# Turn 54 of four gather walks goes to GpSimd alone, and TensorE makes 39 instead of 26 columns in each GAT walk

## The chip, the core and the metric

One core of a Trainium2 chip runs the whole program in one launch. Its engines are TensorE (PE, with its weight loads PEld), VectorE (DVE), ScalarE (ACT), GpSimd (POOL) and SyncE (SP), each with an instruction stream of its own, and they meet at semaphores. The metric is the device time of one execution in microseconds (us), as the median of several runs.

## The reference

Four graph layers run one after the other on 6250 nodes with 128 features and 100,000 edges that are sorted by destination. After each layer comes a residual sum and a layer norm. Cut to what matters here:

```python
# L0: edge-gated sum
theta = x[dst] - x[src]
w = sigmoid(relu(theta @ W1 + b1) @ W2 + b2)
agg = segment_sum(w * theta, dst)
# L1: like a GAT, with source and destination exchanged (edge_row = src)
# L2: edge attention
scores = sum(q[src] * k[dst], -1) / sqrt(16) + edge_attr @ We + be
attn = softmax of scores over the edges of one dst
agg = segment_sum(v[src] * attn, dst)
# L3: two GAT layers, 4 heads of 32
e = leaky_relu(alpha_src[src] + alpha_dst[dst], 0.2)
alpha = softmax of e over the edges of one dst
out = segment_sum(h[src] * alpha, dst) + b
```

In all of them a row of a node table has to be fetched for the source of each edge, `h[src]`, and summed over the edges of one destination.

## The kernel before, in words

The program has phases `ph` 0 to 5. Phases 0 and 2 to 4 end in a *walk* over all edges: walk 0 is L0, walk 2 is the attention layer, and walks 3 and 4 are the two GAT layers. (Phase 1 sorts the edges by source and does its pass over them without gathers.) The 100,352 edge places lie as 128 partitions of 784 columns. A walk has 56 *turns* (`NG`) of 14 columns (`B`). One column of a turn is one gather: an indirect DMA on POOL that fetches 128 table rows, one for each partition (L814). A row has 256 f32 in walk 0, 264 in walk 2 and 136 in walks 3 and 4 (`GW`).

The gathers of a turn go into one of two halves of the tile `rows` (`row_slot`). POOL fills one half while VectorE works on the other, and before it fills a half again it waits on `rows_used` until VectorE has read it (in walk 0 ScalarE). VectorE waits for the 14 columns (`rows_landed`) and computes the scores of the turn. ScalarE takes their exponentials (L1355), VectorE multiplies the rows by them and runs the sum along the edges, and ScalarE saves the sums of the turn to memory (L1374). In walks 3 and 4 the running sum is one scan in PSUM (L2235), ScalarE then copies it out (L1368) and writes the gates of the next turn (L1310). In walks 0 and 2 SP loads a tile `dstf` for each turn (L669).

Two devices take columns away from POOL.

- **Side turn.** Turn 54 (`SIDE`) has a tile of its own (`side_tile`). In walk 0, SP fetches 10 of its 14 columns by single-row copies. In walk 2, SP fetches 10 and ScalarE 4. In walks 3 and 4, SP fetches 12. A single-row copy loads one node number from `src` into a register and issues one DMA for one row of the table (SP L621, ScalarE L1320). So there are 128 copies for each column. SP does its share between the `dstf` loads in walks 0 and 2 and all at once in walks 3 and 4. ScalarE does its share in walk 2 at the end of each of the first 52 turns: 2 or 3 partitions, 8 or 12 copies. POOL fetches what is left (L806): 4 columns, none, and 2.
- **Marked turns.** In walks 3 and 4, the last column of a marked turn is made by TensorE from the table in SBUF (`aux`). Before the change these are the odd turns from 3 to 53, 26 in each walk. VectorE builds a diagonal matrix of the 128 wanted node numbers (`ask_marked`, L1419). TensorE spreads them to all partitions (L1045), VectorE subtracts its own row number and compares with the first node of each of 49 blocks, in 7 compares of 7 blocks (`mark_nodes`, 128x896 each, L1415), and TensorE multiplies the 49 resulting matrices with the 49 blocks of the table (L1051). ScalarE copies the 136 sums into the half of `rows` (`keep_marked`, L1332 and L1334), and VectorE waits for that copy (`marked_out`) ahead of the marked turn. The compares of a marked turn are made in two parts, 4 after the scan of two turns earlier and 3 after the scan of the turn before. The compares rotate through 4 tiles (`marks`), and TensorE may start on a target only after the sums of the one before have been copied out.

ScalarE's loop body, where the copies of walk 2 stand behind the save of the sums and so ahead of the next turn's exponentials:

```python
act.dma_start(states[ph]..., sums[...]).then_inc(sums_saved[s], 16)   # L1374
if marked(ph, g + 1):
    keep_marked(g + 1)
if ph == 2 and g < SIDE - 2:
    side_rows(range(g * P // (SIDE - 2), (g + 1) * P // (SIDE - 2)))
```

Of the kernel before, what the change touches and what calls it, by code (L numbers as in the profile page):

```python
# [7 lines left out]
ALU = mybir.AluOpType  # L8
# [5 lines left out]
D = 128  # L14
# [21 lines left out]
SIDE_COLS = {0: 10, 2: 10, 3: 12, 4: 12}  # L36
ACT_COLS = {0: 0, 2: 4, 3: 0, 4: 0}
# [30 lines left out]
def build(nc, a, out):  # L68
    with ExitStack() as ctx:
# [189 lines left out]
        columns = wt[:, :, :].rearrange("p s b -> p (s b)")  # L259
# [16 lines left out]
        marked_rows = psA[:, 2560:2696]  # L276
        wanted_by_all = psA[:, 3072:3072 + P]
        apart = psA[:, 3072 + P:3072 + 2 * P]
# [182 lines left out]
        def marked(ph, g):  # L461

            return ph >= 3 and 3 <= g < NG and row_slot(ph, g) == 1

        def marked_turns(ph, g=NG):

            return sum(marked(q, k) for q in TURN if q < ph for k in range(NG)) + sum(marked(ph, k) for k in range(g))
# [10 lines left out]
        def side_gathered_at(ph):  # L478

            return 16 * sum(B - n - ACT_COLS[q] for q, n in SIDE_COLS.items() if q <= ph)  # L480

# [215 lines left out]
        def _(pool):  # L697
# [52 lines left out]
            for ph in range(6):  # L750
# [42 lines left out]
                else:  # L793
# [8 lines left out]
                    for g in range(NG):  # L802
                        s = row_slot(ph, g)
                        if s is None:
                            for j in range(SIDE_COLS[ph] + ACT_COLS[ph], B):
# [24 lines left out]
        def _(pe):  # L830
# [91 lines left out]
            for ph in range(5):  # L922
# [115 lines left out]
                def marked_columns():  # L1038
# [4 lines left out]
                    for n in range(marked_turns(ph, 0), marked_turns(ph)):  # L1043
                        pe.wait_ge(marks_made, (KG + 1) * n + 1)
                        pe.matmul(wanted_by_all, ones[:, :], wanted, start=True, stop=True).then_inc(marks_read, 1)  # L1045
                        pe.wait_ge(marked_out, n)
                        for q in range(KG):
                            pe.wait_ge(marks_made, (KG + 1) * n + q + 2)
                            for b in range(KB):
                                k = q * KB + b  # L1050
                                m = pe.matmul(marked_rows, marks[(KG * n + q) % NM][:, b, :], aux[:, k, :], start=k == 0, stop=k == NB - 1)  # L1051
                            m.then_inc(marks_read, 1)
# [27 lines left out]
        def _(act):  # L1080
# [87 lines left out]
            numbers_of = [act.alloc_register(f"act_row{j}") for j in range(B)]  # L1168
# [4 lines left out]
            for ph in range(6):  # L1173
# [139 lines left out]
                def side_rows(parts):  # L1313

                    w, lo, n = GW[ph], SIDE_COLS[ph], ACT_COLS[ph]
                    for p in parts:
                        act.load(numbers_of[0:n], src[p:p + 1, SIDE * B + lo:SIDE * B + lo + n])
                        for j in range(n):
                            node = act.snap(numbers_of[j])
                            act.dma_start(side_tile[ph][p:p + 1, (lo + j) * w:(lo + j + 1) * w], table[ph][bass.ds(node, 1), :]).then_inc(side_landed[ph], 16)  # L1320

                if ph == 2:
                    act.wait_ge(src_in, 48)
                    act.wait_ge(tab_saved, 16 * KG * TURN[ph])

                def keep_marked(t):

                    n = marked_turns(ph, t)
                    row = turn_rows(ph, t)[:, B - 1, :]
                    act.wait_ge(marks_read, (KG + 1) * (n + 1))  # L1330
                    act.wait_ge(rows_used, free_at(ph, t))
                    act.activation(row[:, 0:132].rearrange("p (h d) -> p h d", h=4)[:, :, 0:32],  # L1332
                                   marked_rows[:, 0:D].rearrange("p (h d) -> p h d", h=4), ACT.Copy)
                    act.activation(row[:, 132:136], marked_rows[:, 132:136], ACT.Copy).then_inc(marked_out, 1)  # L1334
# [5 lines left out]
                for it in range(IT if ph != 1 else 0):  # L1340
                    for s in range(2):
# [36 lines left out]
                        if ph == 2 and g < SIDE - 2:  # L1378
                            side_rows(range(g * P // (SIDE - 2), (g + 1) * P // (SIDE - 2)))
# [14 lines left out]
        def _(dve):  # L1394
# [512 lines left out]
            for ph in range(6):  # L1907
# [329 lines left out]
                def marks_open():  # L2237
# [4 lines left out]
                    link(dve.tensor_copy(columns[:, 0:IT], src[:, :].rearrange("p (i b) -> p i b", b=2 * B)[:, :, 2 * B - 1]))  # L2242

                def ask_marked(t):

                    ts(wanted, ident[:, :], columns[:, t // 2:t // 2 + 1], ALU.mult).then_inc(marks_made, 1)

                def mark_nodes(t, parts):
# [203 lines left out]
```

## Time and profile before

| what | us |
|---|---|
| median of 3 runs | 6648.43 (6647.48 to 6648.61) |
| the profiled execution, its own time | 6639.15 |
| its span, first to last instruction | 6637.4 |
| POOL busy in the span | 4196.1 (63%) |
| VectorE busy | 5061.8 (76%) |
| TensorE busy | 2101.9 (32%) |
| ScalarE busy | 1344.0 (20%) |

The profile's busy times leave out the issuing of DMAs, register loads and waiting for semaphores. An engine that spends its time on those looks idle in that table. In the profile walk 0 lies between about 220 and 1242 us of the span, walk 2 between 3052 and 4228, walk 3 between 4490 and 5436 and walk 4 between 5587 and 6532.

### The profile page before, as it was taken

Reading aid. Unit: us, or ns where it says so; the run is one execution under the profiler, and the core shown is the slowest. Engines: PE = TensorE matmul, PEld = TensorE weight load, DVE = VectorE, ACT = ScalarE, POOL = GpSimd, SP = SyncE. Lnnn points to the kernel's source line nnn. Section 1 sums busy time; section 2 is a strip of 40 time slices with the busy share of each in tenths; the row PEclk is TensorE's granted clock in tenths of the full one; section 3 lists DMA queues with packets and bytes.
Section 4 is the critical chain, followed back from the end, with each engine's and each line's share of the span. In section 5 each row is a group of like instructions: output and inputs, shape, how many; then the busy total and the mean of one; then the engine's idle time right before and its main releaser. Section 6 shows DMA issues by size and latency. Waiting matters only on the chain. (4 is left out here: it accounts for less than half of the span.)

```text
span 6637.4 us, 66896 instructions
## 1 busy us (share of the span) xinstructions
PE 2101.9 (32%) x13249; PEld 1923.6 (29%) x13249; DVE 5061.8 (76%) x9945; ACT 1344.0 (20%) x3452; POOL 4196.1 (63%) x4345
## 2 busy tenths in 40 slices
PE   7100000245555534331000000373444432444451
PEld 6100000135454433331000000253444431444441
DVE  7778888799999969986677777676766664666666
ACT  0122222211111114421000000252222221222223
POOL 1777777657777750046666666337777767777775
PEclk9555555555555555555555555686777765777775
DMA  9766666334444447845555555213334432344443
GB/s 383 212 212 204 204 207 210 110 110 133 137 133 135 132 149 293 296 141 171 181 189 187 189 189 187 84 27 111 114 114 116 116 100 75 111 116 116 116 116 88
DMA packets 347841, 1031.28 MB, mean 155 GB/s; under 512 B 104870, under 2 KB 173826, under 8 KB 339999
## 3 DMA queue, kind: packets, MB, share of 16 engines
q0 software_dynamic: 163168, 393.18, 21.2%
q1 hardware_dynamic: 127906, 346.70, 15.2%
q10 hardware_dynamic: 56348, 287.12, 11.6%
q14 instruction: 315, 2.57, 0.1%
q8 instruction: 104, 1.70, 0.1%
HBM read 599.35 MB, written 427.39 MB: 155 GB/s over the span
## 5 line engine op out<-in xcount | busy, mean ns | idle before, releaser
L814 POOL DMA_INDIRECT rows<-table,src x3028 | 2884.4, 953 | 1109.2 <-issue 912.9
L727 POOL DMA_INDIRECT by_src<-ebuf,place x784 | 767.1, 978 | 274.9 <-issue 238.7
L1426 DVE SCALAR_TENSOR_TENSOR psA<-psA,cont,dstf 128x128 f32<-128x128 f32 (+1 forms) x2349 | 836.7, 356 | 48.2 <-ACT ebuf L1133 27.4
L1051 PE MATMUL psA<-aux,ebuf 128*128 128x136 f32 x3822 | 637.8, 340 | 700.1 <-DVE ebuf L1415 700.1
L1051 PEld LDWEIGHTS psA<-aux,ebuf 128*128 128x128 f32 x3822 | 617.3, 247 | 714.5 <-issue 421.9
L912 PE MATMUL psA<-attr,sums 128*128 128x49 f32 x1568 | 406.0, 403 | 470.9 <-DVE attr L1605 470.9
L1426 DVE SCALAR_TENSOR_TENSOR sums<-sums,cont,psA 128x128 f32<-128x128 f32 (+1 forms) x1512 | 519.3, 343 | 30.1 <-ACT psA L1349 29.1
L912 PEld LDWEIGHTS psA<-attr,sums 128*128 128x128 f32 x1568 | 396.9, 326 | 477.0 <-DVE attr L1605 477.0
L2235 DVE TENSOR_TENSOR_SCAN psA<-rows,psA 128x1980 f32<-128x1980 f32 x112 | 480.0, 4286 | 3.9
L1415 DVE TENSOR_TENSOR sc<-rows,ebuf 128x56 f32<-128x56 f32 x110 | 27.8, 253 | 506.4 <-ACT rows L1334 273.8
L1066 PE MATMUL psA<-dstf,ones 128*128 128x512 f32 x10 | 9.9, 1113 | 1262.0 <-DVE dstf L2392 1262.0
L1066 PEld LDWEIGHTS psA<-dstf,ones 128*128 128x128 f32 x10 | 2.7, 317 | 1263.6 <-issue 1263.6
L884 PE MATMUL psA<-msg,ebuf 128*128 128x49 bf16 x588 | 63.5, 276 | 951.5 <-DVE msg L1415 951.5
L1355 ACT ACTIVATE psA<-df 128x60 f32<-128x60 f32 (+1 forms) x168 | 40.4, 241 | 1575.6 <-issue 1059.3
L821 POOL DMA_INDIRECT fixr<-states,fixi x5 | 4.7, 945 | 549.8 <-DMA states<-sums 473.2
L1415 DVE TENSOR_TENSOR psA<-rows,psA 128x1848 f32<-128x1848 f32 (+1 forms) x165 | 346.5, 2100 | 0.1
L1368 ACT ACTIVATE sums<-psA 128x1848 f32<-128x1848 f32 x112 | 191.5, 1710 | 709.9 <-DVE psA L2235 709.9
L884 PEld LDWEIGHTS psA<-msg,ebuf 128*128 128x128 bf16 x588 | 54.4, 144 | 960.4 <-DVE msg L1415 960.4
L738 POOL DMA_INDIRECT sums<-states,nidx x245 | 256.5, 1047 | 81.1 <-issue 72.2
L746 POOL DMA_INDIRECT spread_wide<-rows,nidx x147 | 157.8, 1074 | 216.3 <-DMA spread_wide<-sums 144.2
L1051 PE MATMUL psA<-aux,attr 128*128 128x136 f32 x1274 | 218.8, 338 | 225.9 <-DVE attr L1415 225.9
L1415 DVE TENSOR_TENSOR ebuf<-psA,indeg 128x896 f32<-128x896 f32 x273 | 284.9, 1083 | 2.7
(376 smaller groups left out, 6676.9 us busy)
## 6 DMA issues: line engine op xcount, KB each, us to landing
dstf<-spread_wide SPq DMA_DIRECT2D x168, 924.0 KB
states<-sums ACTq DMA_DIRECT2D x150, 952.0 KB, 3.7
rows<-by_src SPq DMA_DIRECT2D x55, 1035.0 KB, 5.1
states<-sums ACTq DMA_DIRECT2D x56, 1008.0 KB
spread_wide<-sums SPq DMA_DIRECT2D x56, 924.0 KB, 25.1
states<-sums ACTq DMA_DIRECT2D x56, 903.0 KB
msg<-table SPq DMA_DIRECT2D x3072, 0.5 KB
rows<-table,src POOLq DMA_INDIRECT x3028
```

The source lines that it names most:

```text
L727: pool.indirect_dma_start(by_src[:, :], bass.IndirectOffsetOnAxis(ap=place[:, s, j:j + 1], axis=0), payload[:, s, j, :], None).then_inc(so ...
L738: pool.indirect_dma_start(nrows[g % NS][:, b * w:(b + 1) * w], None, states[ph - 1][:, :], bass.IndirectOffsetOnAxis(ap=nidx[:, order, k:k ...
L746: pool.indirect_dma_start(spread[ph][:, :], bass.IndirectOffsetOnAxis(ap=nidx[:, 1, k:k + 1], axis=0), zslot(ph, g)[:, b * ZW[ph]:(b + 1) ...
L814: pool.indirect_dma_start(rows[:, at:at + GW[ph]], None, table[ph][:, :], bass.IndirectOffsetOnAxis(ap=src[:, g * B + j:g * B + j + 1], ax ...
L884: m = pe.matmul(cells, hotS[:, :, j], hotSH[:, :, j], start=False, stop=True, skip_group_check=True)
L912: pe.matmul(t, hotT[s][:, j, :], cell[:, :, j], start=True, stop=False)
L1051: m = pe.matmul(marked_rows, marks[(KG * n + q) % NM][:, b, :], aux[:, k, :], start=k == 0, stop=k == NB - 1)
L1355: act.activation((chain_exq if ph >= 3 else exq)[:, 0:n], df[:, 0:n], ACT.Exp).then_inc(weights_ready, 1)
L1368: act.activation(S3[:, :, 0:F], chain_msg.rearrange("p (f b) -> p b f", b=B + 1)[:, 1:B + 1, :], ACT.Copy).then_inc(states_turned, 1)
L1415: return dve.tensor_tensor(o_, a_, b_, op)
L1426: return dve.scalar_tensor_tensor(o_, a_, s_, b_, op0, op1)
L2235: tell(dve.tensor_tensor_scan(chain_msg, chain_gate, chain_msg, 0.0, ALU.mult, ALU.add), su)
```

## The change

The single-row copies are removed in all four walks: `SIDE_COLS` is empty, `ACT_COLS` is gone, `row_slot` has no side turn any more, and POOL gathers turn 54 into `rows` like any other. The loops that issued the copies in SP's stream (`side_open`, `side_rows`) are never entered, ScalarE's are deleted.

In walks 3 and 4, TensorE makes the last column of 39 turns, those from 3 to 53 whose number modulo 4 is not 2. The 273 compares (39 times 7) are no longer tied to two certain turns: after the scan of turn `g` VectorE makes the compares up to number 21(g+1)/4, some 5.25 in each turn, from turn 0 to 51. The request for the next target is sent at the fifth compare of a target (`ASK_AT = 4`), and the first ahead of turn 0. TensorE's sums alternate between two places in PSUM (`marked_rows`), so that it may start on a target when the one two before has been copied out.

Gathers of POOL in one walk: 774 before and 784 after in walk 0, 770 and 784 in walk 2, 746 and 745 in walks 3 and 4.

```diff
 SIDE = 54
-SIDE_COLS = {0: 10, 2: 10, 3: 12, 4: 12}
-ACT_COLS = {0: 0, 2: 4, 3: 0, 4: 0}
+SIDE_COLS = {}
...
-        marked_rows = psA[:, 2560:2696]
+        marked_rows = [psA[:, 2560:2696], psA[:, 3584:3720]]
         wanted_by_all = psA[:, 3072:3072 + P]
-        apart = psA[:, 3072 + P:3072 + 2 * P]
+        apart = psA[:, 2048 + P:2048 + 2 * P]
...
-            return ph >= 3 and 3 <= g < NG and row_slot(ph, g) == 1
+            return ph >= 3 and 3 <= g < SIDE and g % 4 != 2
+        MARKED = sum(marked(3, k) for k in range(NG))
+        CHUNKS = MARKED * KG
+        ASK_AT = 4
+        def asked_at(ph, n):
+            return (KG + 1) * (MARKED * (ph - 3) + n) + 1 - (KG - ASK_AT if n else 0)
+        def made_at(ph, n, q):
+            return (KG + 1) * (MARKED * (ph - 3) + n) + q + 2 + int(q >= ASK_AT and n < MARKED - 1)
+        def chunks_by(g):
+            return min(CHUNKS, -(-21 * (g + 1) // 4))
...
+                    spread_wanted(0)
+                    for n in range(MARKED):
+                        if n >= 2:
+                            pe.wait_ge(marked_out, MARKED * (ph - 3) + n - 1)
                         for q in range(KG):
-                            pe.wait_ge(marks_made, (KG + 1) * n + q + 2)
+                            if q == ASK_AT and n < MARKED - 1:
+                                spread_wanted(n + 1)
+                            pe.wait_ge(marks_made, made_at(ph, n, q))
...
-                        if ph == 2 and g < SIDE - 2:
-                            side_rows(range(g * P // (SIDE - 2), (g + 1) * P // (SIDE - 2)))
...
+                def mark_nodes(i):
+                    n, q = i // KG, i % KG
+                    if q == ASK_AT and n < MARKED - 1:
+                        ask_marked(n + 1)
+                    if q == 0:
+                        dve.wait_ge(marks_read, asked_at(ph, n))
+                        if n:
+                            dve.wait_ge(marks_made, made_at(ph, n - 1, KG - 1))
                         link(ts(apart, wanted_by_all, own_row, ALU.subtract))
+                    if i >= NM:
+                        dve.wait_ge(marks_read, made_at(ph, (i - NM) // KG, (i - NM) % KG))
+                    tt(marks[i % NM], apart.unsqueeze(1).to_broadcast([P, KB, P]),
+                       first_of[:, q * KB:(q + 1) * KB].unsqueeze(2).to_broadcast([P, KB, P]), ALU.is_equal).then_inc(marks_made, 1)
...
-                                if marked(ph, g + 2):
-                                    mark_nodes(g + 2, range(0, 4))
-                                if marked(ph, g + 1):
-                                    mark_nodes(g + 1, range(4, KG))
+                                for i in range(chunks_by(g - 1), chunks_by(g)):
+                                    mark_nodes(i)
```

## Rows read from the trace of the kernel before

**Rows 1.** Page, part 4: the chain that ended last, shares by line.
```profile
POOL rows L814 20%; POOL sums L738 2%; PE psA L962 1%; DVE psA L2235 1%; POOL spread_slim L746 1%; PE psA L974 0%; DVE rows L1415 0%; DVE psA L1415 0%; PE psA L833 0%; PE psA L949 0%; PE psA L1051 0%; PE psA L938 0%; ACT rows L1177 0%; DVE small L1702 0%; ACT rows L1201 0%
```

**Rows 2.** Waits, walk 2 (2950 to 4230 us): total us, times, longest.
```profile
ACT psA L1355 <- issue: 1052.1, 52, 22.6
DVE fixr L1415 <- ACT psA L1355: 288.9, 56, 7.9
...
POOL rows L814 <- DVE psA L1415: 190.9, 50, 6.2
```

**Rows 3.** Timeline, one turn of walk 2: start, us, engine, instruction, [idle before].
```profile
3722.35 7.76 ACTq L1320 DMA_DIRECT2D aux<-table  x12
...
3730.57 0.29 DVE L1415 TENSOR_TENSOR fixr<-sums,psA 128x136 f32<-128x136 f32 x1 [6.49 <-ACT psA L1355]
```

**Rows 4.** Timeline, first gathers and last turns of walk 2.
```profile
3052.59 0.97 POOL L814 DMA_INDIRECT rows<-table,src  x1 [0.31 <-issue]
...
3068.87 0.95 POOL L814 DMA_INDIRECT rows<-table,src  x1 [0.30 <-issue]
...
3071.94 2.02 DVE L1415 TENSOR_TENSOR rows<-rows,psA 128x1792 f32<-128x1792 f32 x1 [9.43 <-DMA rows<-table,src]
...
3092.62 0.95 POOL L814 DMA_INDIRECT rows<-table,src  x1 [0.30 <-issue]
...
4198.02 2.02 DVE L1415 TENSOR_TENSOR aux<-aux,psA 128x1792 f32<-128x1792 f32 x1
...
4213.98 2.02 DVE L1415 TENSOR_TENSOR rows<-rows,psA 128x1792 f32<-128x1792 f32 x1
...
4220.00 0.29 DVE L1415 TENSOR_TENSOR fixr<-sums,psA 128x136 f32<-128x136 f32 x1 [0.44 <-ACT psA L1355]
...
4227.87 1.22 DVE L2392 TENSOR_TENSOR dstf<-ident,sums 128x1024 f32<-128x1024 f32 x1
```

**Rows 5.** Timeline, VectorE at the start of turns 53 and 54 of walk 0.
```profile
1193.81 2.02 DVE L1415 TENSOR_TENSOR rows<-psA,rows 128x1792 f32<-128x1792 f32 x1 [1.30 <-DMA rows<-table,src]
...
1210.55 2.02 DVE L1415 TENSOR_TENSOR ebuf<-psA,ebuf 128x1792 f32<-128x1792 f32 x1
```

**Rows 6.** Waits of POOL in walk 3 (4480 to 5440 us).
```profile
POOL rows L814 <- issue: 226.8, 744, 0.3
```

**Rows 7.** Timeline, a turn of walk 3 between two others.
```profile
4910.50 2.09 DVE L1415 TENSOR_TENSOR ebuf<-psA,indeg 128x896 f32<-128x896 f32 x2
...
4911.21 0.94 POOL L814 DMA_INDIRECT rows<-table,src  x1 [0.30 <-issue]
...
4918.71 0.26 DVE L1415 TENSOR_TENSOR sc<-rows,ebuf 128x56 f32<-128x56 f32 x1 [4.12 <-DMA rows<-table,src]
...
4920.45 0.30 DVE L1415 TENSOR_TENSOR psA<-sums,psA 128x132 f32<-128x132 f32 x1 [0.34 <-ACT psA L1355]
...
4927.09 1.71 ACT L1368 ACTIVATE sums<-psA 128x1848 f32<-128x1848 f32 x1 [6.33 <-DVE psA L2235]
```

**Rows 8.** TensorE in walk 3: a first request and one later burst (timeline).
```profile
4520.62 0.77 PE L1045 MATMUL psA<-digits,ones 128*128 128x128 f32 x2 [45.12 <-DVE digits L1419]
...
4843.82 3.51 PE L1051 MATMUL psA<-aux,attr 128*128 128x136 f32 x14 [10.21 <-DVE attr L1415]
4847.13 5.42 PE L1051 MATMUL psA<-aux,ebuf 128*128 128x136 f32 x42
```

**Rows 9.** Windows of that burst: stretch, us, PE busy (records), granted clock, DMA share, GB/s.
```profile
4843.00:4847.00 4.00, 3.18 (x14) 0.50 0.70 245
4847.00:4853.00 6.00, 5.54 (x44) 0.92 0.35 95
```

**Rows 10.** Timeline, the last gather and the last turn of walk 3.
```profile
5423.18 0.94 POOL L814 DMA_INDIRECT rows<-table,src  x1 [0.30 <-issue]
...
5425.79 0.25 DVE L1415 TENSOR_TENSOR sc<-rows,ebuf 128x56 f32<-128x56 f32 x1
...
5429.68 0.30 DVE L1415 TENSOR_TENSOR psA<-sums,psA 128x132 f32<-128x132 f32 x1 [2.50 <-ACT psA L1355]
```

## What the change should do to the time

> **What bounds the kernel now.** I read the chain that ended last first [rows 1]: its largest item by far is L814, POOL's gathers. So each walk is asked one question: does POOL ever wait in it? For that I read POOL's waits by walk, and where there is none, a gather more or less is its full pitch. In walk 3 all of POOL's idle time is its own issuing, 226.8 us before 744 gathers or 0.30 each, and it waits for nobody [rows 6]. One gather is 0.94 and 0.30 [rows 7], so 1.25 us, and the walk is gathers in a row. Walk 4 is the same program. Walk 0 is nearly so: at the start of turn 53 VectorE had waited 1.30 us for gathers [rows 5].
>
> Walk 2 is the other case. POOL waits 190.9 us there, in 50 places, for VectorE to free a half of the tile [rows 2]. VectorE in its turn waits 288.9 us in 56 turns for ScalarE's exponentials, and these come late by "issue": ScalarE was doing something that the profile doesn't count as busy, for 1052.1 us before 52 of them [rows 2]. The timeline names it. In one turn ScalarE issued 12 single-row copies in 7.76 us, and VectorE stood idle for 6.49 us until the exponential behind them was done [rows 3]. The last turns, for which ScalarE has no copies, show the same wait at 0.44 us [rows 4]. So walk 2 is bound by DMA issue on ScalarE, through VectorE.
>
> **Walk 2, part by part.** *Removed:* ScalarE's 512 copies. Of VectorE's 288.9 us, 56 times 0.44 or 24.6 us stay as the plain way to ScalarE and back, and 264 us go. What is late next? VectorE alone takes 15.96 us for a turn, from 4198.02 to 4213.98 with no copy in the way [rows 4]. POOL takes 32 gathers in 40.03 us, from 3052.59 to 3092.62, which is 1.251 each or 17.5 us for 14 [rows 4]. So POOL becomes the bound, and part of the 264 us turns into VectorE's waiting for gathers, 1.55 us a turn. *Added:* POOL's 14 gathers of turn 54.
>
> The new end: first gather at 3052.59; the 784th starts 783 times 1.251 or 979.5 us later, at 4032.1; it is usable 3.07 us after its start, as in turn 0 (3068.87 to 3071.94); the last turn takes 13.89 us (4213.98 to 4227.87). That ends walk 2 at 4049.1 instead of 4227.87 [rows 4]: **178.8 us less**. The other way round: 264 us less 55 turns of 1.55 us gives 179.
>
> POOL needs its half free about 14 us after a turn lands. VectorE frees it some 8.4 us into the turn: 4213.98 to 4220.00, and the product behind it, which is about as long as the 2.02 us operation there [rows 4]. Hence no new wait there. The faster turn asks the DMA engines for more per us. I take the pitch to hold at 1.251. Its other end is walk 0's turn: VectorE's 16.74 us, which include no wait (1193.81 to 1210.55), and the 1.30 us of waiting, 18.0 us in all [rows 5]. That would cost 56 times 0.5 or 28 us.
>
> The copies of SP in walk 2 (and 0) stand between its tile loads, and no wait of VectorE is put down to those loads within the turns; their removal is counted as nothing.
>
> **Walk 0.** POOL gathers 10 columns more, 12.5 us, but the side turn never saved that much: its turn 54 started 16.74 us after turn 53, as soon as VectorE was free, and turn 55 likewise [rows 5]. At POOL's pace both come 18.0 us after the one before. **2.5 us more.**
>
> **Walks 3 and 4, the ends.** 745 gathers instead of 746: 1.25 us less each. And at the end of walk 3 turn 55 followed turn 54 so closely that ScalarE was still at work on 54: VectorE waited 2.50 us for the exponential [rows 10] where 0.34 is usual [rows 7], 2.16 us. With turn 54 gathered by POOL, turn 55 lands a whole turn later and finds ScalarE free. The last gather, 1.25 us earlier, lands about when turn 55 began before (5423.18 to 5425.79, [rows 10]) less that, so both count: 3.4 us each, **6.8 us less** for two walks.
>
> **Walks 3 and 4, the stream.** This part is costed at nothing, and the cover is POOL's pitch. Four turns have 56 columns, 3 of them TensorE's: 53 gathers, 66.2 us. Against that:
> - *VectorE.* One turn from its first operation to the end of the scan is 8.38 us (4918.71 to 4927.09), two compares take 2.09 [rows 7]. Four turns: 33.5 us, 21 compares 21.9, and 3 requests and 3 subtractions, which are 128 elements against a compare's 896 and which I put at 0.4 each: 57.8. Slack 8.4 us in four turns.
> - *TensorE.* After a pause its clock was granted at 0.50, 1.2 GHz, and the 14 records of one compare took 3.51 us; the next 42 took 5.42, 1.81 for 14, with 0.92 granted, so mostly 2.4 GHz [rows 8, 9]. Of 5.25 compares in a turn I take one at 3.51 and 4.25 at 1.81, with a request: 11.6 of 16.6 us.
> - *The new waits.* TensorE waits until the target before last has been copied out; behind it in its queue are only the compares' products. VectorE may run 4 tiles ahead, 4.2 us of compares. The copy comes after ScalarE's 1.71 us copy of the sums [rows 7] and its gates, the same number of elements: about 3.9 us after the scan, less than the 4 tiles. If VectorE does wait, behind it are the next turn's scores, and POOL hears of it only when 8.4 us per four turns are used up. From both sides: nothing, to nothing.
>
> Here a rule of the skill speaks against the change. First the row: a gather at 4911.21 took its usual 0.94 us while two compares ran, from 4910.50 for 2.09 us [rows 7]. The Trainium skill, "SBUF — State Buffer", section "Who interferes with whom", says that VectorE and GpSimd share a port pair, and that a VectorE instruction in a two-port mode, or one with two SBUF inputs against a GpSimd instruction that reads SBUF, shuts the other out until it is over. The compare takes one input from PSUM, and by that exception the trace agrees; if the rule held for the compare as well, the time would be rival 3's.
>
> **The sum.** -178.8 + 2.5 - 6.8 = -183 us. Against the profiled execution's 6639.15 that is 6456. The median is 9.3 us above it, which I leave as it is: 6648.4 - 183 = **6465 us**. Within 0.2%, 13 us, is about what a measurement of this kernel can't tell from no change.
>
> **The rivals.**
> 1. *Walk 2 goes at walk 0's pitch*, by transfers or by operations that slow a gather: 28 us of the gain are lost, **6493**. For it: walk 0's turns. Against it: 32 gathers at 1.251 in this walk with copies running beside them.
> 2. *TensorE stays at 1.2 GHz in walks 3 and 4* and takes POOL's place. The place is the product of each compare, the price 3.51 us for 14 records: 273 of them 958 us, 39 requests at 0.77 [rows 8] 30 more. The stream begins when turn 0 is done (17.5 of gathers, 2.6 to land, 8.4) and three turns follow it, some 33 us: 1050 us where the walk takes 946 (its first gather at 4490 to 5436). Twice 104 us turn -183 into +25: **6673, slower**. It decides from a mean of about 3.1 us. Against it: the records after the first 14 ran at 1.8 after pauses as long as those to come; for it: pauses stay.
> 3. *The compares shut POOL out.* 13 more targets, 91 more compares in each walk, at up to 1.05 us: 191 us, **6656, no change**. The gather in rows 7 speaks against it.
> 4. *The copies cost nothing*, as something else makes the exponential late: then walk 2 stays, and **6644** is left. The 0.44 us of the last turns speak against it.
>
> **How the numbers follow.** Forecast 0.80, its own range 6450 to 6480: landings may quicken without the copies, and the 9.3 us may shrink with them; a few us of pitch stand on the other side. Rival 1: 0.11. Better than 6450: 0.02. Rival 2: 0.03. Rivals 3 and 4: 0.02 each. So the range is 6450 to 6493. Faster 0.93 (forecast, rival 1, better), same 0.04, slower 0.03.
>
> **What would show it.** In walk 2, VectorE's wait for the exponential at 0.44 us in every turn, POOL without waits for VectorE, VectorE waiting about 1.5 us a turn for gathers, and a walk of 997 us instead of 1175. In walk 0 turn 54 lands 18 us behind 53. In walks 3 and 4 the pitch of 1.25 us from end to end, with VectorE's idle time in four turns down to some 8 us. I am wrong if POOL shows waits in walks 3 and 4 (rivals 2 and 3), or if in walk 2 the wait for the exponential stays.

## The result and the profile after

The changed kernel takes 6469.68 us (median; 6467.87 to 6475.87) where the kernel before took 6647.28 (6639.28 to 6648.76) on the same chip: a ratio of 0.9736, with a 95% interval of 0.9726 to 0.9747. It is faster, by 177.6 us, where 183 were forecast. From trace to trace it is 6639.15 - 6467.30 = 171.9 us. The two numbers differ because the profiled execution of the kernel before lay some 8 us under its own median, and that of the kernel after 2.4 us.

The page of the kernel after, part 1 (busy us, share of the span, instructions):

```profile
PE 2419.1 (37%) x15849; PEld 2232.9 (35%) x15849; DVE 5272.6 (82%) x10179; ACT 1344.4 (21%) x3504; POOL 4217.4 (65%) x4367
```

TensorE was busy for 317 us more and VectorE for 211 us more than before, and the time fell. Busy time alone would have misled here. [rows 1] have no useful counterpart: the chain that ended last in the new trace covers 1% of the span and doesn't reach back to the walks. So I read the stretches by their waits and landmarks instead.

The waits of walk 2 after (2950 to 4100 us; total us, times, longest), which answer to [rows 2]. The gathers are now L829, the exponential is L1364 and VectorE's products are L1422:

```profile
POOL rows L829 <- issue: 245.1, 784, 1.4
DVE rows L1422 <- DMA rows<-table,src: 105.4, 40, 9.3
...
DVE fixr L1422 <- ACT psA L1364: 24.6, 56, 0.4
```

VectorE's wait for the exponential is 24.6 us in 56 turns: exactly the 0.44 us of a turn without copies that [rows 4] showed. POOL has no wait for VectorE left, and VectorE waits for gathers instead: 105.4 us in 40 turns. The bound has moved from ScalarE to POOL, as forecast.

Timeline after, three starts of a turn in walk 2, and some of the gathers between them, one of which stands out:

```profile
3538.96 2.02 DVE L1422 TENSOR_TENSOR rows<-rows,psA 128x1792 f32<-128x1792 f32 x1 [1.32 <-DMA rows<-table,src]
3540.81 0.94 POOL L829 DMA_INDIRECT rows<-table,src  x1 [1.34 <-issue]
3542.06 0.94 POOL L829 DMA_INDIRECT rows<-table,src  x1 [0.30 <-issue]
...
3554.56 0.95 POOL L829 DMA_INDIRECT rows<-table,src  x1 [0.30 <-issue]
...
3562.51 2.02 DVE L1422 TENSOR_TENSOR rows<-rows,psA 128x1792 f32<-128x1792 f32 x1 [7.67 <-DMA rows<-table,src]
...
3578.46 2.02 DVE L1422 TENSOR_TENSOR rows<-rows,psA 128x1792 f32<-128x1792 f32 x1
```

The gather at 3540.81 is the 381st of the walk. It began after 1.34 us of issuing instead of 0.30. Such a pause comes after gathers 128, 254, 380, 506, 632 and 758 of the walk, so every 126 gathers. It lies in POOL's own stream, and a turn with one lands late: the last gather of this turn began at 3554.56, and VectorE could start 7.95 us later, where the turn before had started 2.93 us after its last gather. POOL doesn't wait for that; VectorE makes it up in the turns behind, of which the row at 3578.46, without a wait, is the first.

Timeline after, VectorE at the start of turns 53, 54 and 55 of walk 0, which answers to [rows 5]:

```profile
1196.07 2.02 DVE L1422 TENSOR_TENSOR rows<-psA,rows 128x1792 f32<-128x1792 f32 x1 [1.23 <-DMA rows<-table,src]
...
1217.07 2.02 DVE L1422 TENSOR_TENSOR rows<-psA,rows 128x1792 f32<-128x1792 f32 x1 [4.36 <-DMA rows<-table,src]
...
1234.13 2.02 DVE L1422 TENSOR_TENSOR rows<-psA,rows 128x1792 f32<-128x1792 f32 x1
```

Turn 54 landed 21.0 us behind turn 53, not 18.0.

The waits of walk 3 after (4310 to 5270 us), which answer to [rows 6]:

```profile
POOL rows L829 <- issue: 227.0, 745, 0.3
PE psA L1074 <- DVE ebuf L1422: 165.8, 39, 13.6
DVE sc L1422 <- DMA rows<-table,src: 121.6, 46, 9.2
...
DVE ebuf L1422 <- PE psA L1074: 17.1, 28, 1.8
...
DVE attr L1422 <- PE psA L1074: 6.0, 9, 1.6
```

POOL still waits for nobody: 0.30 us of issuing before each of 745 gathers. VectorE now does wait for TensorE to free a `marks` tile, but for 23.1 us in the whole walk, beside 121.6 us of waiting for gathers. The waits for gathers are the slack. Turns 53 to 55, which have no compares ahead of them, hold 26.1 us of them. Between the starts of turns 4 and 52 they are 6.8 us in four turns, and the waits for a `marks` tile 1.9: together 8.7, where 8.4 were worked out.

Windows of walk 3 after, which answer to [rows 9] (stretch, us, PE busy (records), then PEld, VectorE, ScalarE and POOL, granted clock, DMA share, GB/s):

```profile
4600.00:4800.00 200.00, 133.11 (x905) 129.69 (x903) 165.15 (x179) 49.74 (x90) 151.24 (x161) 0.83 0.40 115
```

TensorE is busy for 67% of the time with 0.83 granted, a mixture of its two levels. The forecast, 11.6 of 16.6 us, was 70%. In the timeline the first 14 records after a pause take 3.54 us (4705.15) and 42 later ones 6.15 (4708.48), much as in [rows 8].

Timeline after, the last gather and the last turn of walk 3, which answers to [rows 10]:

```profile
5256.56 0.94 POOL L829 DMA_INDIRECT rows<-table,src  x1 [0.30 <-issue]
5259.19 0.25 DVE L1422 TENSOR_TENSOR sc<-rows,ebuf 128x56 f32<-128x56 f32 x1 [9.15 <-DMA rows<-table,src]
5260.93 0.30 DVE L1422 TENSOR_TENSOR psA<-sums,psA 128x132 f32<-128x132 f32 x1 [0.34 <-ACT psA L1364]
```

The wait for the exponential in the last turn is 0.34 us instead of 2.50.

Where the time went, as the time from a walk's first gather to the one gather that follows its turns (`fixr`, L821 before and L836 after):

| stretch | before | after | difference | forecast |
|---|---|---|---|---|
| walk 0 | 1026.4 | 1034.4 | +8.0 | +2.5 |
| walk 2 | 1179.9 | 1008.9 | -171.0 | -178.8 |
| walk 3 | 952.7 | 950.0 | -2.7 | -3.4 |
| walk 4 | 952.0 | 948.9 | -3.1 | -3.4 |
| all between | 2526.4 | 2523.3 | -3.1 | 0 |

### The profile page after: what moved, and what is told of

Read it like the earlier page. It is cut to its first block and busy times, and to the rows that moved or that the text cites. A ratio compares the mean times of both kernels' runs of the same rounds, so it can differ in the third digit from the quotient of the medians.

```text
span 6465.5 us, 53443 instructions
## 1 busy us (share of the span) xinstructions
PE 2419.1 (37%) x15849; PEld 2232.9 (35%) x15849; DVE 5272.6 (82%) x10179; ACT 1344.4 (21%) x3504; POOL 4217.4 (65%) x4367
## 5 line engine op out<-in xcount | busy, mean ns | idle before, releaser
L829 POOL DMA_INDIRECT rows<-table,src x3058 | 2916.6, 954 | 950.1 <-issue 942.5
L1074 PE MATMUL psA<-aux,ebuf 128*128 128x136 f32 x5740 | 871.7, 319 | 335.1 <-DVE ebuf L1422 335.0
L1074 PEld LDWEIGHTS psA<-aux,ebuf 128*128 128x128 f32 x5740 | 844.0, 228 | 351.8 <-DVE ebuf L1422 244.2
L1422 DVE TENSOR_TENSOR ebuf<-psA,indeg 128x896 f32<-128x896 f32 x410 | 434.1, 1085 | 41.0 <-PE psA L1074 36.3
L1364 ACT ACTIVATE psA<-df 128x60 f32<-128x60 f32 (+1 forms) x168 | 40.4, 241 | 1715.3 <-DVE df L1422 1715.3
L1422 DVE TENSOR_TENSOR psA<-rows,psA 128x1848 f32<-128x1848 f32 (+1 forms) x168 | 352.8, 2100 | 0.0
L836 POOL DMA_INDIRECT fixr<-states,fixi x5 | 4.7, 947 | 518.3 <-DMA states<-sums 464.1
L1074 PE MATMUL psA<-aux,attr 128*128 128x136 f32 x1904 | 302.3, 321 | 99.1 <-DVE attr L1422 99.1
L1074 PEld LDWEIGHTS psA<-aux,attr 128*128 128x128 f32 x1904 | 287.6, 229 | 104.8 <-DVE attr L1422 65.5
L1422 DVE TENSOR_TENSOR rows<-rows,psA 128x1792 bf16<-128x1792 bf16 (+3 forms) x118 | 231.1, 1958 | 112.0 <-DMA rows<-table,src 105.4
## 6 DMA issues: line engine op xcount, KB each, us to landing
states<-sums ACTq DMA_DIRECT2D x150, 952.0 KB, 3.9
rows<-by_src SPq DMA_DIRECT2D x55, 1035.0 KB, 5.1
```

The source lines that it names most:

```text
L829: pool.indirect_dma_start(rows[:, at:at + GW[ph]], None, table[ph][:, :], bass.IndirectOffsetOnAxis(ap=src[:, g * B + j:g * B + j + 1], ax ...
L1074: m = pe.matmul(marked_rows[n % 2], marks[(KG * n + q) % NM][:, b, :], aux[:, k, :], start=k == 0, stop=k == NB - 1)
L1364: act.activation((chain_exq if ph >= 3 else exq)[:, 0:n], df[:, 0:n], ACT.Exp).then_inc(weights_ready, 1)
L1422: return dve.tensor_tensor(o_, a_, b_, op)
```

## The experiments

Each ran beside the kernel before on one chip, in four batches: the medians of before were 6640.48 (e1 to e4), 6635.95 (e5 to e8), 6635.53 (e9, e10) and 6652.79 (e11, e12). Ratios are to that kernel. Batches ran on different chips, so where two of them are set against each other, the difference of the traces' spans is given too.

**e1: which copies matter?** The kernel before without ScalarE's 512 copies (POOL gathers those 4 columns), all else kept.

```diff
-ACT_COLS = {0: 0, 2: 4, 3: 0, 4: 0}
+ACT_COLS = {0: 0, 2: 0, 3: 0, 4: 0}
...
-                        if ph == 2 and g < SIDE - 2:
-                            side_rows(range(g * P // (SIDE - 2), (g + 1) * P // (SIDE - 2)))
```

> The kernel before with one edit: ScalarE's 512 single-row copies of walk 2 are gone and POOL gathers those 4 columns of turn 54; SyncE's copies and the 26 marked turns stay. Theory (ScalarE's issuing holds up the exponentials, SyncE's copies cost nothing, POOL's pitch is the next bound): walk 2 becomes as short as in the changed kernel, some 171 us less than before, and 3 more because turns 54 and 55 follow at VectorE's 16 us; about 6473 us, POOL without waits for VectorE in walk 2. Rival (all single-row copies together load the DMA queues): only a part comes, ScalarE's 512 of 4864 copies, some 20 to 90 us.

Measured: 6465.36 us, ratio 0.9736 (0.9720 to 0.9752). That is the whole gain of the change, from ScalarE's share of walk 2 alone. Walk 2 takes 1005.0 us, and VectorE's long wait is gone there (2950 to 4100 us):

```profile
DVE fixr L1413 <- ACT psA L1355: 26.0, 56, 1.8
```

**e2 and e3: put them back into the kernel after.** ScalarE copies 4 columns (e2) or 2 (e3) of turn 54 in walk 2, at the old place in its stream; SyncE copies nothing and POOL gathers the rest.

```diff
-SIDE_COLS = {}
+SIDE_COLS = {2: 4}                       # e3: {2: 2}
...
+                        act.load(numbers_of[0:n], src[p:p + 1, SIDE * B:SIDE * B + n])
...
+                        if ph == 2 and g < SIDE - 2:
+                            side_rows(range(g * P // (SIDE - 2), (g + 1) * P // (SIDE - 2)))
```

> The changed kernel with ScalarE's copies of walk 2 put back (4 columns of turn 54, 512 copies), SyncE issuing none and POOL the other 10. Theory: the whole loss of walk 2 comes back, 165 to 175 us over the changed kernel, about 6640 us, and VectorE's wait for the exponential is near 289 us again. Rival: a small part of it.

> As before, but ScalarE copies 2 columns instead of 4 (256 copies, as many register loads). Theory: ScalarE is then some 8 us into a turn when it is free, about 2 us after the scores; VectorE's turn grows from 15.5 to about 17.7 us, which is POOL's pitch, so next to nothing of it shows: 0 to 25 us over the changed kernel. Rival (each copy costs the same): half of what the whole set costs, about 85 us.

Measured: e2 6500.67 us, 0.9790 (0.9774 to 0.9806), some 35 us over e1 and e3 and not 170. e3 6465.79, 0.9738: nothing. Waits of e2 in walk 2 (2950 to 4120 us):

```profile
DVE fixr L1434 <- ACT psA L1374: 140.1, 56, 5.0
...
POOL rows L825 <- DVE psA L1434: 33.0, 24, 3.0
```

The same number of copies, 512, at the same place in the stream cost VectorE 140.1 us of waiting here and 288.9 in the kernel before [rows 2]. So the copies as such don't explain the 171 us, and my theory was short of something. The timeline gives the block that ScalarE puts between two exponentials, from the end of the issue of the save to the end of the last copy, as a mean over 52 turns: 10.60 us before, 7.80 in e2, 6.55 in e3. More than the whole difference lies ahead of the first copy: 4.36 us before, 0.71 in e2. (Behind that, e2 takes 0.85 us longer.) I put this down to SyncE, which in the kernel before copies at the same time, and tested that next.

**e4: SyncE's copies back alone.** The kernel after with SyncE's columns as before.

```diff
-SIDE_COLS = {}
+SIDE_COLS = {0: 10, 2: 10, 3: 12, 4: 12}
```

> The changed kernel with SyncE's copies put back alone (10, 10, 12 and 12 columns of turn 54), none on ScalarE, 39 marked turns. Theory: they cost nobody anything and relieve POOL: 12 gathers or 15 us less in walks 3 and 4, of which 2.2 return as the wait of the last turn, about 13 us each; some 5 us in walk 0 and 3 in walk 2; 34 us under the changed kernel, about 6436 us. Rival (the copies disturb by their transfers): at the changed kernel's time or over it.

Measured: 6430.36 us, 0.9683 (0.9667 to 0.9699). As expected, SyncE's copies cost nothing and take gathers off POOL. This version beats both kernels; it is 39 us under the kernel after, 35 by the traces.

**e5: the two engines' copies apart in time.** The kernel before, in which SyncE begins its copies of a turn only when the turn's exponential is done.

```diff
+                        if ph == 2 and g >= 2:
+                            sp.wait_ge(weights_ready, g - 1 + ph * NG)
                         if ph in SIDE_COLS and 1 <= g < SIDE - 1:
```

> The kernel before with one wait more: in walk 2 SyncE issues its copies of a turn only when ScalarE has done that turn's exponentials, so that ScalarE's copies come first and SyncE's behind them; no copy is removed. Theory (formed on the second and third run: ScalarE's block is long because both queues start their copies at the same moment, the 4.4 us ahead of the first copy being the sign of it): the pause falls to about 0.7 us, the block to about 8 us, and walk 2 to some 30 us over the changed kernel's; about 6500 us. Rival (it is enough that SyncE copies at any time): the time of before, 6640 us.

Measured: 6589.5 us, 0.9931 (0.9914 to 0.9947). A miss: 46 us gained, not some 135. The stretch ahead of ScalarE's first copy fell only from 4.36 to 3.35 us, and the block is 9.61. The copies of SyncE stood elsewhere, and the pause stayed.

**e6: fewer columns for TensorE.** The kernel after with 26 marked turns in the even stream.

```diff
-            return ph >= 3 and 3 <= g < SIDE and g % 4 != 2
+            return ph >= 3 and 3 <= g < SIDE and g % 2 == 1
...
-            return min(CHUNKS, -(-21 * (g + 1) // 4))
+            return min(CHUNKS, -(-7 * (g + 1) // 2))
```

> The changed kernel with 26 columns made by TensorE instead of 39, the odd turns as before, 3.5 compares a turn in an even stream; nothing else. Theory (POOL's pitch is the bound of walks 3 and 4, VectorE and TensorE have slack): 13 gathers of 1.25 us more in each walk, 32.5 us over the changed kernel, about 6500 us. Rival (the stream itself costs something): less than that, as 26 columns disturb less.

Measured: 6501.07 us, 0.9794 (0.9778 to 0.9811), as expected: in walks 3 and 4 a column is worth its full pitch on POOL.

**e7: more columns.** e4 with 45 marked turns.

```diff
-            return ph >= 3 and 3 <= g < SIDE and g % 4 != 2
+            return ph >= 3 and 3 <= g < SIDE and g % 8 != 2
...
-            return min(CHUNKS, -(-21 * (g + 1) // 4))
+            return min(CHUNKS, -(-49 * (g + 1) // 8))
```

> SyncE's copies alone put back, as in the fourth run, and 45 columns made by TensorE instead of 39 (every turn from 3 to 53 but those that are 2 modulo 8; 6.125 compares a turn). Theory: 6 gathers less in each walk, 15 us under the fourth run, about 6415 us; VectorE's slack of 8 us in four turns falls to about 3. Rival (VectorE's or TensorE's stream takes POOL's place): no gain or a loss, with POOL waiting.

Measured: 6459.16 us, 0.9736 (0.9719 to 0.9752). A miss: 29 us slower than e4, 26 by the traces; walks 3 and 4 are 16.0 and 13.4 us longer than in e4. Waits of its walk 3 (4270 to 5260 us):

```profile
DVE ebuf L1422 <- PE psA L1074: 56.2, 60, 1.8
...
POOL rows L829 <- DVE psA L1422: 31.7, 30, 1.6
...
DVE psA L1426 <- PE psA L1062: 16.7, 12, 1.9
...
DVE attr L1422 <- PE psA L1074: 16.2, 17, 1.7
...
DVE sc L1422 <- DMA rows<-table,src: 4.8, 2, 4.6
```

The slack is used up: VectorE waits for gathers twice in the whole walk, and POOL now waits for VectorE in 30 places. VectorE's waits for TensorE are 56.2 + 16.7 + 16.2 = 89.1 us, 23.1 in the kernel after. That is 6.4 us in four turns, and the expectation had left VectorE a slack of about 3. VectorE and TensorE together are the bound.

**e8: where does TensorE become the bound?** The kernel after with each product of the marked columns made twice into the same sums, which are halved.

```diff
-                                m = pe.matmul(marked_rows[n % 2], marks[(KG * n + q) % NM][:, b, :], aux[:, k, :], start=k == 0, stop=k == NB - 1)
+                                for r in range(2):
+                                    m = pe.matmul(marked_rows[n % 2], marks[(KG * n + q) % NM][:, b, :], aux[:, k, :], start=k == 0 and r == 0, stop=k == NB - 1 and r == 1)
...
```

> The changed kernel with every product of the marked columns issued twice and the sums halved on the way out: a compare's products then take about 3.6 us, the price at which the second rival of the prediction lets TensorE become the bound. By its sum: 273 times 3.62, 15 for the requests, 29 ahead and 33 behind, 1065 us for a walk of 948; twice 117 us, about 6700 us, with POOL waiting for VectorE. If TensorE has more slack than that sum gives it, less, down to nothing.

Measured: 6515.61 us, 0.9817 (0.9801 to 0.9833), some 46 us over the kernel after, 50 by the traces. A miss in size. A window and the waits of walk 3 (4300 to 5330 us):

```profile
4700.00:4800.00 100.00, 100.00 (x866) 100.00 (x865) 78.81 (x82) 24.37 (x40) 72.08 (x77) 1.00 0.39 113
```

```profile
DVE ebuf L1423 <- PE psA L1075: 104.2, 65, 2.2
DVE attr L1423 <- PE psA L1075: 34.3, 22, 2.2
POOL rows L829 <- DVE psA L1423: 32.4, 36, 2.5
```

TensorE doesn't pause in this window, and 1.00 is granted: 2.4 GHz. A compare's 28 records take 28 x 100 / 866 = 3.23 us; in the kernel after its 14 took 133.11 x 14 / 905 = 2.06. Walk 3 is 971.1 us instead of 950.0. The expectation had left TensorE its pauses and its lower level; without pauses the clock paid much of the work back.

**e9 and e10: what of SyncE's share makes ScalarE's pause?** The kernel before, in walk 2 with SyncE's register loads but no copies of its own (e9, POOL gathers those columns), and with its copies but no register loads (e10, which leaves out the right rows of turn 54 in 10 columns).

```diff
                         node = sp.snap(numbers_of[j])
+                        if ph == 2:                       # e9
+                            continue
...
+                    if ph == 2:                           # e10
+                        for j in range(n):
+                            sp.dma_start(side_tile[ph][p:p + 1, j * w:(j + 1) * w], table[ph][p * n + j:p * n + j + 1, :]).then_inc(side_landed[ph], 16)
+                        continue
```

> The kernel before, in which SyncE in walk 2 still reads its 1280 node numbers into registers, turn by turn, but issues no copy; GpSimd gathers those 10 columns, ScalarE keeps its 512 copies. It tells what of SyncE's share makes ScalarE's block of a turn (save to last copy) 10.6 us instead of the 7.8 us that it takes when ScalarE copies alone. If it is the DMAs that SyncE issues (one path that both engines' small DMAs go through): the block falls to about 7.8, VectorE waits some 140 us for the exponentials instead of 289, and the time is that of the kernel before without ScalarE's copies (6465) plus 6 more gathers (7.5) plus 31 for the block: about 6504. If it is SyncE's register loads and the mere length of its instruction stream: the block stays near 10.6 and the time at about 6640.

> The counterpart: the kernel before, in which SyncE's 1280 copies of walk 2 fetch fixed rows p*10+j, so that no register is loaded and no address is worked out; the same number of DMAs of the same size goes out at the same places. It leaves out the right rows of turn 54 in 10 of 14 columns. If the DMAs that SyncE issues are the cause: ScalarE's block stays near 10.6 us and the time near 6640 (a little less if SyncE, now quicker, is done sooner in each turn). If it is the register loads or the instruction stream: block about 7.8 us, VectorE's wait for exponentials about 140 us, and about 6465 + 31 = 6495.

Measured: e9 6667.17 us, 1.0049 (1.0032 to 1.0065); e10 6643.35, 1.0011 (1.0002 to 1.0021). Both theories fall. With either half of SyncE's share gone, ScalarE's block stayed: 11.16 us in e9, 10.71 in e10. So I looked at what ScalarE itself does in the pause. The trace has it when asked for the line of the register load. ScalarE's timeline in one turn of the kernel before, the save and the copies behind it:

```profile
3320.99 0.36 ACTq L1374 DMA_DIRECT2D states<-sums  x1
3326.14 5.03 ACTq L1320 DMA_DIRECT2D aux<-table  x8
```

The line L1317 in the same kernel (duration in ns as min/median/max, first and last start): first the load between these two, then the next of that turn, then all of walk 2:

```profile
L1317 ACTq TENSOR_LOAD <-src x1: 4596/4596/4596, 3321.4 to 3321.4; - x1
...
L1317 ACTq TENSOR_LOAD <-src x1: 1240/1240/1240, 3328.1 to 3328.1; - x1
...
L1317 ACTq TENSOR_LOAD <-src x128: 1121/1240/5202, 3089.3 to 4168.4; - x128
```

The pause is one instruction: `act.load`, which reads 4 node numbers from the SBUF tile `src` into registers. The same line in e2 (L1336), one load right behind a save, then all:

```profile
L1336 ACTq TENSOR_LOAD <-src x1: 512/512/512, 3314.3 to 3314.3; - x1
...
L1336 ACTq TENSOR_LOAD <-src x128: 497/602/2299, 3098.9 to 4033.6; - x128
```

e2 gave ScalarE columns 0 to 3 of the turn, which I had not counted as a difference; in the kernel before they are 10 to 13. ScalarE's instructions are otherwise the same ones in the same order. So the load read 4 numbers from column 756 of `src` in e2, and from column 766 before.

**e11 and e12: other columns, the same work.** e11 is e2 with ScalarE's columns moved to 10 to 13. e12 is the kernel before, all copies kept, with the columns dealt out the other way round.

```diff
-                        act.load(numbers_of[0:n], src[p:p + 1, SIDE * B:SIDE * B + n])
+                        act.load(numbers_of[0:n], src[p:p + 1, SIDE * B + B - n:SIDE * B + B])   # e11
...
-                w, at, n = GW[ph], SIDE * B, SIDE_COLS[ph]
+                w, at, n, lo = GW[ph], SIDE * B + ACT_COLS[ph], SIDE_COLS[ph], ACT_COLS[ph]      # e12, SyncE
...
-                    w, lo, n = GW[ph], SIDE_COLS[ph], ACT_COLS[ph]
+                    w, lo, n = GW[ph], 0, ACT_COLS[ph]                                            # e12, ScalarE
```

> e2 with one thing changed: ScalarE's 4 columns of turn 54 are columns 10 to 13, as in the kernel before, instead of 0 to 3 (GpSimd gathers 0 to 9). SyncE copies nothing. The same instructions run in the same order; only the place in src from which ScalarE's register loads read, and the place in the tile to which it copies, are 10 columns further on. In the kernel before a register load of ScalarE took 1.24 us (median) and up to 5.2, in e2 0.60 and up to 2.3. If the place read from is the cause (4 numbers from column 766 on cost more reads than 4 from 756 on, and the first load of a block stands in line behind the save's traffic): loads of 1.24 and more, a block of about 10.6 us, VectorE waiting some 290 us for exponentials, and about 6500 + 52 x 2.8 = 6645 us. If it is SyncE's share in walk 2, of whatever kind: 6500 as e2.

> The kernel before with all copies of both engines kept, and the columns of turn 54 dealt out the other way round: ScalarE takes columns 0 to 3 and SyncE columns 4 to 13 (4 to 15 of nothing else; walks 0, 3 and 4 as before). If the place that ScalarE's register loads read from is the cause: loads of about 0.6 us, a block of about 7.8 us instead of 10.6, and the time of the kernel before without ScalarE's copies (6465) less 4 gathers (5) plus 31: about 6491. If both queues' copies at once are the cause: no change, 6636.

Measured: e11 6674.56 us, 1.0037 (1.0022 to 1.0051); e12 6479.88, 0.9739 (0.9723 to 0.9755). The loads of e11, and its waits in walk 2 (2950 to 4300 us):

```profile
L1336 ACTq TENSOR_LOAD <-src x128: 1121/1248/5207, 3102.9 to 4213.1; - x128
```

```profile
DVE fixr L1434 <- ACT psA L1374: 319.6, 56, 8.6
POOL rows L825 <- issue: 220.9, 721, 1.6
POOL rows L825 <- DVE psA L1434: 215.6, 49, 6.9
```

The loads of e12, and its waits in walk 2 (2950 to 4100 us):

```profile
L1317 ACTq TENSOR_LOAD <-src x128: 492/592/1958, 3098.5 to 4006.6; - x128
```

```profile
POOL rows L814 <- issue: 241.1, 770, 1.5
...
DVE fixr L1415 <- ACT psA L1355: 88.1, 56, 4.5
```

This shows the place that the loads read from to be the cause. In e11 nothing but the columns moved, and walk 2 went from 1035.0 to 1211.2 us. SyncE loads nothing there, so its own loads, which moved in e12 too (from column 756 to 760), aren't needed for the effect. The copies write other columns as well, but the time is in the loads: a turn's loads take 1.79 us (mean) in e2 and 6.40 in e11, 5.96 in the kernel before and 1.67 in e12. The block changes by less than its loads, 3.40 and 3.51 us, since the copies behind cheap loads take a little longer. In e12 all 512 copies of ScalarE and all of SyncE's stay, POOL gathers not one column more, and walk 2 falls from 1179.9 to 1008.7: 171.2 us, as much as the change gained there. The block of ScalarE (mean us) against walk 2, for all versions with ScalarE's copies:

| version | block | walk 2 | VectorE's wait for exponentials |
|---|---|---|---|
| e3 | 6.55 | 1005.3 | 57.6 |
| e12 | 7.09 | 1008.7 | 88.1 |
| e2 | 7.80 | 1035.0 | 140.1 |
| e5 | 9.61 | 1128.0 | 236.9 |
| before | 10.60 | 1179.9 | 288.9 |
| e10 | 10.71 | 1185.5 | 294.4 |
| e9 | 11.16 | 1208.9 | 317.9 |
| e11 | 11.20 | 1211.2 | 319.6 |

From e2 on they lie on one line. From e2 to e11 it is 176.2 us for 3.40 us of block, 51.8 us for one: one for one in each of the 52 turns with copies. Up to about 7.1 us the block is nearly free, since POOL's 17.6 us a turn cover it: e3 and e12 lie within 4 us of the 1005.0 of e1, which has no copies of ScalarE.

## Why the prediction came out as it did

**The chain of waits in walk 2: right.** The wait for the exponential went to 0.44 us in every turn, POOL's waits for VectorE went away, and POOL's pitch took over.

**The cause given for it: wrong in part.** The step that failed is "walk 2 is bound by DMA issue on ScalarE", with the 12 copies in 7.76 us as its evidence [rows 3]. The row was right, but it was neither the whole block nor copies alone: ahead of it stood a register load of 3.64 us (at 3718.5), and two more of 1.20 us were inside it. Over the 52 turns the loads are 5.96 us of the block's 10.60. I read "issue" as issuing DMAs and didn't ask for the line of the load. The change removes loads and copies together, and the sum took its size from VectorE's wait and POOL's pitch, whatever filled the block; so the time came out without the cause being right. Where only a part was put back, the same theory failed: e2 was expected at 6640 and took 6500.67. A kernel that keeps every copy and moves the loads by ten columns gains as much as the change (e12). Rival 4 ("something else makes the exponential late") was nearer to the mechanism than its 0.02 says, though not in its result, since that something went with the copies.

**Walk 2's size: 7.8 us off.** The pitch was taken as 1.251 us from the first 32 gathers [rows 4]. Over the walk it was 986.8 / 783 = 1.2603 us (first gather at 3061.8, last at 4048.6). The six pauses of 1.0 us, one each 126 gathers, make 6.3 us of the 7.3 that this is worth; a sample of 32 couldn't hold one. Before, part of them lay under POOL's waits. Rival 1, with 28 us, pointed at the pitch and had it too large.

**Walk 0: 5.5 us off.** Turn 54 was put 18.0 us behind turn 53, and came 21.0 us behind: its gathers held a pause (1.22 us of issuing at 1197.91) and one gather of 1.67 us (1200.42), and the data landed 4.7 us after the start of the last one (1212.39). Turn 55 followed 17.06 us later. That is 2.1 us net, and turn 53 was already 3.4 us later in the walk than before, from pauses and slower gathers.

**SyncE's copies counted as nothing: right**, by e4. What the prediction didn't draw from it is that they are worth keeping: at no cost they take 10 to 12 columns of turn 54 off POOL in each walk. The 35 us (39 by the medians) by which e4 beats the kernel after are what this part of the change gave away.

**Walks 3 and 4: right.** They gave 2.7 and 3.1 us of the 3.4 each. The stream was covered: POOL's pitch held from end to end, VectorE's waits for gathers and tiles were 8.7 us in four turns against 8.4 worked out, and TensorE was busy for 67% against 70%. The gather in [rows 7] had shown that a compare doesn't hold up a gather. The Trainium skill, "SBUF — State Buffer", section "Who interferes with whom", bears on that: its lockout is for two SBUF inputs or two-port modes, and the trace agrees with the exception, as POOL's issuing time beside 273 compares is the same 0.30 us a gather (227.0 / 745) as before beside 182 (226.8 / 744).

**Rival 2** (TensorE at 1.2 GHz takes POOL's place) decides "from a mean of about 3.1 us" per compare. e8 brought the mean to 3.23 us and walk 3 became 21 us longer, with POOL waiting for VectorE: the point was about right. The rival's own sum, 273 x 3.23 + 30 + 28.5 + 33 = 973 us, lies some 2 us from the walk's 971.1. What the rival had wrong is that such a load would stay at the lower level: without pauses the upper one was granted. **Rival 3** (compares shut POOL out) falls with the 0.30 us. How near the cover is to its end shows e7: 6 columns more, and VectorE and TensorE are the bound.

**The 9.3 us between the profiled execution and the median: luck.** They were left as they were, but in the kernel after they are 2.4. By the traces the forecast was 6456 and 6467.30 came, 11 us more: walk 2's 7.8 and walk 0's 5.5, less some 2 elsewhere. The smaller gap to the median took 7 of them back. So 6465 against 6469.68 looks closer than the sum was.

## What to carry to other kernels

- When "issue" is what a late engine waits for, ask the trace for each line of its loop, register loads too. They count as neither busy nor DMA time, and one of them can be longer than the copies behind it (4.60 us ahead of eight copies that took 5.03 - 1.24 = 3.79). Prefer a place in memory and in the stream that makes the load cheap before giving its work to another engine.
- A cover has an edge: ScalarE's block was nearly free up to 7.1 us a turn and cost one for one beyond. Work out how long a turn of the bound is and size the extra work to it, here by fewer copies or by cheaper loads, rather than take it away altogether. Work on an engine that bounds nothing, as SyncE's copies, is worth keeping.
- A pitch from a few dozen instructions misses what comes once in a hundred. Take it from the first and the last start of a long stretch without waits.

## What the hardware showed that was not expected

**A register load depends on where it reads.** 4 numbers from column 756 of `src` took 0.60 us (median), 4 from column 766 took 1.25. The Trainium skill, "DMA: Bandwidth & Descriptors", section "Latency and other measured facts", gives a floor of about 600 ns for such a load. The median of the cheap loads agrees, but the first ones of a block, at 0.51, lie below it, and here the measurement decides. The rule behind the place isn't settled: two numbers from column 756 took 1.28 (median in e3):

```profile
L1336 ACTq TENSOR_LOAD <-src x128: 689/1277/2837, 3099.6 to 4005.7; - x128
```

So neither the column nor the count decides alone. Whether the alignment of the address does was not tried.

**Right behind a large save the load from column 766 grows, those from column 756 don't.** The first load of a block, behind a save of 1008 KB, took 4.3 us from column 766 in the kernel before and 4.7 in e11 (medians of 52). From column 756 it took 0.51 for 4 numbers (e2, e12) and 1.15 for 2 (e3). That the long one stands in line behind the save's or SyncE's traffic is only argued, and why those of e3 don't is open; e5, where SyncE's tile load and copies fell at other times, shortened the stretch by 1.0 us.

**POOL pauses for about 1 us every 126 gathers** in walks 0 and 2, and not at all in 745 gathers of walk 3 (longest issuing time 0.3). The rows of the turn that holds a pause come later still: in walk 2, the first five such turns started 7.8 to 8.0 us after their last gather began, and turns that had to wait without a pause 2.9 to 3.2. Why was not tried.

**Twice the products cost TensorE less than twice the time.** A compare's products took some 2.06 us in the kernel after and 3.23 in e8, 1.57 times as long. In the kernel after, with pauses between the targets, 0.83 was granted from 4600 to 4800 us of walk 3; in e8, without a pause from 4500 to 5200, 1.00: a part of it at the lower level there, all at 2.4 GHz here.
